# The block boundary between two layers taken out: second layer's first batch prepared inside the first layer's last batch, last output norm inside the second layer's first steps

### What is the reference?

```python
# layer 0
h = relu(layernorm(x))
q, k, v = h @ Wq.T + bq, h @ Wk.T + bk, h @ Wv.T + bv          # split into 4 heads
scores = clip(q k^T / 8, -10, 10); scores = where(adj == 0, -10, scores)
attn = softmax(scores over each chunk of 256 keys)              # 8 chunks, contexts added
out = (sum over chunks of attn @ v) @ Wo.T + bo + h
x = x + layernorm(out) * gamma + beta
# layer 1
h = relu(layernorm(x))
q = h @ W                                                       # split into 4 heads
e = leaky_relu(q.a_src[:, None] + q.a_dst[None, :], 0.2)
attn = softmax(where(adj > 0, e, -9e15))
x = x + elu(attn @ q)
```

### What does the change do?

Both layers now share one block, and most tiles. A class `Shared` holds the tensors and semaphores that both use; layer-2 tiles become views of layer-1 buffers (`p` of the stacked q and k, `r` of the exponential tiles, `u` of `v`, the mask of the limits). The last batch of layer 1 also prepares batch 0 of layer 2, whose input `x1[0]` is long in DRAM: statistics and norm in its first 32 chunks, eight groups of transposes, sixteen projections by `W`, the maxima, exponentials and the row of source terms in its last 32. The addition of beta to the last batch's residual moves behind the last chunk; the output projection and the statistics of the last batch stay there. The second half of that norm (`last_shift`, `last_gain`) and the count of empty rows (`count_lone`) move into the first steps of layer 2's batch 0.

```diff
+    def project_second(t):                                  # PE, first layer
+        if t == 0:
+            pe.wait_ge(s.wa_step, 8)
+        pe.wait_ge(behind_free, j_pj + t + 1)
+        for kt in range(KT):
+            last = by_columns(pj[:, 0:FX], hT[:, kt, t * P:(t + 1) * P], wx[:, kt, :], kt == 0, kt == KT - 1)
+        last.then_inc(behind_ready, 1)
...
         for ch in range(CHUNKS):
             if ch + 2 < CHUNKS:
                 scores(ch + 2)
             if ch % 2:
                 total(ch // 2)
+            c = ch % C_PR
+            if ch >= CHUNKS - C_PR and c // NCH == PJ // NCH:
+                project_second(2 * (c - PJ))
             apply(ch)
             behind(ch)
+            if ch >= CHUNKS - C_PR:
+                second_layer(c)                             # project_second(2 * (c - PJ) + 1), row of r_c
+        make_mean()
         for g in range(G_WO):
+            if g == 0:
+                pe.wait_ge(inverse_ready, CHUNKS)
+            elif g == 1:
+                pe.wait_ge(s.mean_moved, 1)
+            else:
+                pe.wait_ge(behind_free, j_tail + g)
             wait_context(B - 1, g // 2)
-            pe.wait_ge(clipped, 2 + JC * CHUNKS)
-            pe.wait_ge(behind_free, j_wo(B - 1) + G_WO + G_QK + max(g, 1))
             project_context(g, tail_bank(g)).then_inc(behind_ready, 1)
...
+        def move_pj(t):                                     # DVE, first layer
+            dve.wait_ge(behind_ready, j_pj + t + 1)
+            nc.vector.tensor_copy(h[:, t, :], pj[:, 0:F])
+            nc.vector.tensor_copy(s.sd[:, t, :], pj[:, F:FX]).then_inc(behind_free, 1)
...
+        def last_gain(k):
+            post(B - 1, k, tail_bank(k)).then_inc(pair_done, 1)
...
-            for t in range(NT):                             # ACT, second layer
...
-            act.wait_ge(pool_step, 2)
-            make_rstd(0)
-            make_h(0)
-            for k in range(G_TR):
-                move_group(0, k, k % 2)
...
+        act.wait_ge(s.applied, s.all_applied)
         for hd in range(3):
             make_u(0, hd)
+        s.last_rstd()
+        make_u(0, 3)
+        s.last_norm()
         batches(act, batch)
...
                     for jt in range(NT):                    # DVE, second layer
-                        weigh(b, n, jt)
                         i = n * NT + jt
+                        if first and n == 0 and jt % (NT // M_IN) == 0:
+                            dve.wait_ge(mask_in[jt * M_IN // NT], 16)
+                        weigh(b, n, jt)
+                        if first:
+                            end_first_layer(i)              # last_shift at 1, last_gain(i - 2) at 2 to 9
+                            count_lone(i)                   # lone_b at 13, lone_c at 16
...
+                    if first:
+                        count_lone(n * NT + jt)             # PE, second layer: 64 matmuls at 9, turned at 13
...
+        sp.wait_ge(s.clipped, s.all_clipped)                # SP, second layer
+        load_mask(0)
+        sp.wait_ge(s_out, 16)
+        sp.wait_ge(s.applied, s.all_applied)
+        spread_s(0, (0,))
+        for k in range(1, M_IN):
+            load_mask(k)
+        spread_s(0, (1, 2, 3))
```

More of the change, by code:

```diff
@@ L40, in layer0, with first_layer @@
+first_inputs = []
+def layer0(nc, *inputs):
+    first_inputs[:] = inputs
+def first_layer(nc, s, w1, a1, s_dram, x, adjT, wqT, bq, wkT, bk, wvT, bv, bv_cols, woT, bo, gamma, beta, near, x1):
     B, N, F = x.shape
@@ new lines, in first_layer, with sb, sem @@
+    ctx_ = s.stack
+    def sb(name, shape, dt):
+        return ctx_.enter_context(nc.sbuf_tensor(name, shape, dt))
+    def sem(name):
+        return ctx_.enter_context(nc.semaphore(name))
+    limit, h, hT, v, ctxT, o, part = s.limit, s.h, s.hT, s.v, s.ctxT, s.o, s.part
+    stacks = s.stacks[:].rearrange("p (k n) -> p k n", k=4)
+    kh_st, kl_st, q_st = [stacks[:, k, :].bitcast(F16).rearrange("p (a n) -> p a n", a=2) for k in range(3)]
+    k_hi, k_lo = [stacks[:, 3, k * N // 2:(k + 1) * N // 2].bitcast(F16) for k in range(2)]
@@ new lines, in first_layer @@
+    q_hi, q_lo = [s.halves[:, k * N // 2:(k + 1) * N // 2].bitcast(F16) for k in range(2)]
+    e = s.tiles[:, 0:SLOTS * 2 * IW].rearrange("p (k a n) -> p k a n", k=SLOTS, a=2)
+    both = s.tiles[:, SLOTS * 2 * IW:].rearrange("p (k a n) -> p k a n", k=2, a=2)
+    xr = sb("a_xr", [P, RING, 2, F], F32)
+    wq, wk = [s.wqk[:, k * 2 * F:(k + 1) * 2 * F].rearrange("p (k f) -> p k f", k=KT) for k in range(2)]
+    wv, wo = s.wv, sb("a_wo", [P, KT, F], F32)
+    bq_c, bk_c = sb("a_bq", [P, PAIRS], F32), sb("a_bk", [P, PAIRS], F32)
@@ new lines, in first_layer @@
+    den, pj = s.bank[:, 6, :], s.bank[:, 7, :]
+    FX = F + 8
+    wx = s.wqk[:, 0:KT * FX].rearrange("p (k f) -> p k f", k=KT)
+    wa = s.wv[:, 0, :].rearrange("p (h d) -> p h d", h=4)
+    a_r = s.wv[:, 1, 0:2 * D]
+    last_x = s.hT[:].rearrange("p k n -> p (k n)").rearrange("p (t f) -> p t f", t=NT)
+    weights_in = sem("a_weights_in")
+    adj_in = [sem(f"a_adj_in{k}") for k in range(STAGES)]
+    mask_built = sem("a_mask_built")
+    limit_made = sem("a_limit_made")
+    near_stored = [sem(f"a_near_stored{k}") for k in range(NEAR)]
@@ new lines, in first_layer @@
+    const_ready = sem("a_const_ready")
+    x_begun = [sem(f"a_x_begun{k}") for k in range(X_IN)]
+    last_ready = sem("a_last_ready")
+    last_stored = s.last_stored
+    last_x_in = sem("a_last_x_in")
+    x_in = sem("a_x_in")
+    xr_in = [sem(f"a_xr_in{k}") for k in range(RING)]
+    o_in = sem("a_o_in")
+    beta_added = sem("a_beta_added")
+    pair_done = sem("a_pair_done")
+    x1_stored = sem("a_x1_stored")
+    stats_made = sem("a_stats_made")
+    waited = s.waited
+    mv_ready = sem("a_mv_ready")
@@ new lines, in stack_behind, with batch @@
+            load_pairs(4, G_WO)
+        def batch(b, first, nxt):
+            if first:
+                sp.wait_ge(group_free, G_TR + 4)
+            else:
+                sp.wait_ge(behind_free, j_wo(b) - G_V - G_QK + 1)
+            sp.dma_start(h[:], rows_of(x, b + 1) if nxt else rows_of(x1, 0)).then_inc(x_in, 16)
+            if not first:
+                for k in range(RING):
+                    load_ring(b, k)
+            stack_behind(2 * JC * b * C_PR, j_qk1(b, first) + G_QK, b)
+            if not nxt:
+                sp.dma_start(wx[:, :, 0:F], w1.rearrange("(k p) n -> p k n", p=P)).then_inc(s.w1_in, 16)
+                sp.dma_start(a_r, a1.rearrange("(a n) -> a n", a=1).broadcast_to([P, 2 * D])).then_inc(s.w1_in, 16)
+            if first:
+                sp.wait_ge(mask_built, 2 * NT)
+            else:
+                sp.wait_ge(out_ready, b)
+                sp.dma_start(rows_of(x1, b - 1), o[:]).then_inc(x1_stored, 16)
+                sp.wait_ge(x1_stored, 16 * b)
+            sp.dma_start(o[:], rows_of(x, b)).then_inc(o_in, 16)
+            if nxt:
+                stack_behind(JC * (2 * b + 1) * C_PR, j_qk0(b, first) + G_QK, 0)
@@ new lines, in _ @@
+        sp.wait_ge(group_free, 4 + G_TR + G_QK)
+        stack_k(slice(0, N // 2), k_begun)
+        stack_q(slice(0, 3 * IW), q_begun)
+        stack_k(slice(N // 2, N), k_stacked)
+        stack_q(slice(3 * IW, N), q_stacked)
+        batch(0, True, True)
+        for b in range(1, B - 1):
+            batch(b, False, True)
+        batch(B - 1, False, False)
+        sp.wait_ge(behind_free, j_tail + 1)
+        sp.wait_ge(s.h_summed, KT)
+        sp.dma_start(last_x, rows_of(x, B - 1)).then_inc(last_x_in, 16)
@@ new lines, in _, with add_tiles, add_part, add_bias @@
+        sp.wait_ge(s.prep_free, s.G_PREP)
+        sp.dma_start(s_dram, s.s_rows[:]).then_inc(s.s_out, 16)
+    @block.gpsimd
+    def _(pool):
+        pool.sem_inc(both_ready, 3)
+        pool.memset(ident[:], 0.0).then_inc(pool_step, 1)
+        pool.memset(ones[:], 1.0).then_inc(const_ready, 1)
+        pool.memset(eps_c[:], EPS).then_inc(pool_step, 1)
+        pool.wait_ge(pool_step, 2)
+        pool.affine_select(out=ident[:], in_=ident[:], compare_op=ALU.not_equal, fill=1.0, base=0,
+                           pattern=[[-1, P]], channel_multiplier=1).then_inc(const_ready, 1)
+        pool.wait_ge(weights_in, 208)
+        def add_tiles(ch):
+            s = slot(JC * ch)
+            pool.wait_ge(den_made, ch // 2 + 1)
+            pool.wait_ge(p_ready, JC * (ch + 1))
+            nc.gpsimd.tensor_tensor(both[:, ch % 2, :, :], e[:, s, :, :], e[:, s + 1, :, :],
+                                    ALU.add).then_inc(both_ready, 1)
+        def add_part(ch):
+            pool.wait_ge(normed, ch + 3)
+            if ch % NCH > 1:
+                pool.wait_ge(*added(ch - 1))
+            nc.gpsimd.tensor_tensor(columns(ch), columns(ch), part[:, ch % 2, :], ALU.add).then_inc(ctx_added, 1)
+        def add_bias(b, k):
+            rows = o[:, 2 * k:2 * k + 2, :]
+            pool.wait_ge(o_ready, b * NT + 2 * k + 2)
```

(299 more changed lines are left out.)

2108 lines of the change are left out of this document (909 added, 1199 removed).

### What does the profiler show before the change?

The page is one execution under the profiler, slowest core; times in us unless marked ns, Lnnn a source line. Parts: engine busy times, 40 slices in busy tenths (PEclk is TensorE's granted clock), DMA queues, the critical chain, the costliest instruction groups (busy, mean ns, idle before and its releaser), DMA issues. The chain is left out here.

```text
span 4255.2 us, 110443 instructions
## 1 busy us (share of the span) xinstructions
PE 4077.0 (96%) x48140; PEld 1510.3 (35%) x48140; DVE 3359.2 (79%) x3642; ACT 2560.8 (60%) x4338; POOL 1946.6 (46%) x1109
## 2 busy tenths in 40 slices
PE   6999999999999999999999995899999999999998
PEld 2334334334334334334334332333333333333332
DVE  7776776776776776776776775689898989989898
ACT  6886886886887887887887886332323232222310
POOL 1787787787787787787787794000000000000000
PEclk9999999999999999999999998899999999999999
DMA  7012022022022022022022022202122121202021
GB/s 282 19 34 59 23 62 59 22 64 59 22 63 59 22 64 59 22 63 59 22 63 59 21 63 83 71 21 86 51 55 68 33 82 30 81 21 81 21 66 25
DMA packets 261506, 235.76 MB, mean 55 GB/s; under 512 B 141856, under 2 KB 230304, under 8 KB 254880
## 3 DMA queue, kind: packets, MB, share of 16 engines
q1 hardware_dynamic: 261024, 228.70, 18.6%
HBM read 140.31 MB, written 38.01 MB: 42 GB/s over the span
## 5 line engine op out<-in xcount | busy, mean ns | idle before, releaser
L326 POOL TENSOR_TENSOR a_both<-a_e 128x1024 f32<-128x1024 f32 x512 | 1222.5, 2388 | 649.6 <-PE a_den L795 482.6
L1291 DVE SCALAR_TENSOR_TENSOR b_p<-b_r,b_q,b_mask 128x2048 f32<-128x2048 f32 x512 | 1184.4, 2345 | 132.8 <-PE b_den L1480 123.0
L405 ACT ACTIVATE a_e<-a_e 128x1024 f32<-128x1024 f32 x1024 | 1056.7, 1055 | 279.2 <-DVE a_e L562 265.2
L562 DVE SCALAR_TENSOR_TENSOR a_e<-a_sc,a_limit 128x1024 f32<-128x1024 f32 x1024 | 1201.5, 1215 | 22.9 <-PE a_sc L726 21.9
L785 PE MATMUL a_num<-a_e,a_v 128*32 128x512 f32 x8192 | 973.1, 593 | 28.3 <-DVE a_part L575 20.9
L1476 PE MATMUL b_num<-b_p,b_u 128*32 128x512 f32 x8192 | 978.1, 595 | 17.2 <-DVE b_p L1291 17.2
L726 PE MATMUL a_sc<-a_q_st,a_kh_st 128*32 128x512 f16 x8192 | 811.4, 380 | 18.7 <-DVE a_e L562 14.0
L726 PE MATMUL a_sc<-a_q_st,a_kl_st 128*32 128x512 f16 x8192 | 809.9, 379 | 0.0
L1107 POOL PARTITION_ALL_REDUCE b_top<-b_dmax x8 | 3.0, 372 | 1377.4 <-DVE b_dmax L1280 1325.8
L575 DVE TENSOR_TENSOR a_part<-a_num,a_part 128x512 f32<-128x512 f32 x448 | 308.9, 690 | 400.9 <-ACT a_part L429 399.2
L429 ACT ACTIVATE a_part<-a_den 64x512 f32<-64x512 f32 x1024 | 605.6, 591 | 25.3 <-POOL a_ctxT L334 5.1
(11 more groups left out here) (134 smaller groups left out, 2884.1 us busy)
## 6 DMA issues: line engine op xcount, KB each, us to landing
b_r<-s_rows SPq DMA_DIRECT2D x32, 1024.0 KB, 6.5
a_kh_st<-a_k_hi SPq DMA_DIRECT2D x128, 128.0 KB, 2.3
a_kl_st<-a_k_lo SPq DMA_DIRECT2D x128, 128.0 KB, 2.3
a_h<-x SPq DMA_DIRECT2D x8, 2048.0 KB, 9.1
a_o<-x SPq DMA_DIRECT2D x8, 2048.0 KB, 8.4
b_hv<-x SPq DMA_DIRECT2D x32, 512.0 KB, 5.8
b_xr<-x SPq DMA_DIRECT2D x32, 512.0 KB, 4.2
out<-b_xr SPq DMA_DIRECT2D x32, 512.0 KB, 3.8
```

Source lines behind the costliest of these rows:

```text
L326: nc.gpsimd.tensor_tensor(both[:, ch % 2, :, :], e[:, s, :, :], e[:, s + 1, :, :], ALU.add).then_inc(both_ready, 1)
L405: nc.scalar.activation(tile, tile, ACT.Exp, scale=float(D) ** -0.5).then_inc(p_ready, 1)
L562: nc.vector.scalar_tensor_tensor(e[:, slot(at), :, :], sc[:, 2 * (jt % 2):2 * (jt % 2) + 2, :], -EDGE, spread(limit[:, jt % NT, ib * IW:(i ...
L1291: nc.vector.scalar_tensor_tensor(p[:, jt % PB, :], r[:, n, :], q[:, n, jt:jt + 1], mask[:, jt, :], ALU.max, ALU.mult).then_inc(p_ready, 1)
```

### How fast was the old version?

| | |
|---|---|
| time, median of 3 runs | 4259.91 us (4255.98 to 4260.97) |
| the profiled execution's own time | 4256.97 us |
| its span on the core | 4255.2 us |
| PE busy over the span | 4077.0 us (96%) |
| DVE busy | 3359.2 us (79%) |
| ACT busy | 2560.8 us (60%) |
| POOL busy | 1946.6 us (46%) |
| mean granted TensorE clock | 0.991 of full speed |

### What was predicted before the run?

The prediction took the passage between the layers to be bound by one engine after the other. It summed 75 - 7 - 11 = 57 us saved, so 4260 - 57 = 4203 us, range 4188 to 4222 us.

### Faster or slower?

The edit saved 0.83% of the run time.

The changed kernel takes 4222.85 us (median of 4 runs, 4221.74 to 4223.91); beside it the kernel before took 4259.55 us (4 runs). The ratio is 0.9917 with a 95% interval of 0.9904 to 0.9931, so the change saves 36.7 us.

A forecast was written before the change was run, and what follows sets the result against it.

The forecast's parts named there:

- The passage: Between the layers, from aggregated statistics to the second layer's first tile: that tile starts some 75 us earlier, 4 us tail included.
- The last 32 chunks: Last batch of layer 1: added TensorE work lengthens them to near 152 us, GpSimd loses beta additions; 7 us charged.
- The same term, TensorE's part: Last 32 chunks of layer 1: TensorE gains sixteen projections, 14.45 us, and about 5 us of transposes; 7 us charged.
- The first 32 chunks: Last batch of layer 1: they stay near the 158 us that TensorE fills already; nothing charged.
- The first steps of layer 2: VectorE, already full, gains eight `last_gain` pairs; 11 us charged, with the count of empty rows falling into TensorE's idle time.
- The way to a slower kernel: Last 32 chunks: sixteen projections each stall TensorE about 5 us, losing 80 us, ending near 4276 us; slower by over 0.2%: 0.02.

### Why was the prediction half right?

The main cause of the measured 36.7 us is the passage between the layers: from the last clip of layer 1 to the first tile of weights of layer 2 it fell from 106.2 to 29.4 us, 76.8 us, because statistics, norm, transposes and projections of the second layer's first batch no longer stand in it, nor the block's end and the reloading. Of this, 42.9 us were given back in the chunks ahead of the passage and in the steps behind it.

- **The passage: right.** The prediction read 75 us from the 80 us between the aggregated statistics and the first tile, less 4 us for the mean that ScalarE moves first. Measured: 76.8 us; the first tile begins 0.1 us behind the statistics, and the way from the last clip to them grew by 3.2 us (26.0 to 29.2).
- **The last 32 chunks: the step that failed.** The prediction charged 7 us, from TensorE's added work against its idle time, and took GpSimd to be relieved, since it loses the beta additions. Measured: 25.8 us. More than half of it comes from a term that the sum did not have: the maximum over partitions now stands between two additions that the attention needs. With a plain copy in its place that stretch fell by 13.8 us and the kernel from 4222.85 to 4207.96 us. The instruction is busy for 0.39 us, and GpSimd stands still for 6.1 us ahead of it and 9.4 us behind it; TensorE waited 13.2 us at one point. In the old place the same instruction had waited 5.6 us as well, in plain sight in the chain of waits of the kernel before:

```profile
2683.50 5.56 issue
2689.07 0.39 POOL b_top L1107
2689.48 0.07 DVE b_top_g L1285
```

Only further maxima followed it there, so a way back to additions was never taken and could not be seen. VectorE used the result 0.02 us after the 0.39 us were over, so the 9.4 us behind the maximum in the changed kernel are not the maximum still being worked out. Why they are so long stays open; with the residual's 2 MB load moved out of them they were 7.2 us, and the kernel took 4220.69 us.

- **The same term, TensorE's part: too small.** Without the stall the stretch is still 12.0 us longer than before (151.1 against 139.1), where 7 us were charged. TensorE's work grew by 18.1 us (144.22 against 126.09), near the 19.5 us of the prediction, but 6.9 us of its 13.0 us of idle time stayed, where the prediction left some 2.5 us. So added work lengthened the stretch by two thirds of its own length. GpSimd was relieved as the prediction had it: in the kernel before TensorE waited for it eight times in this stretch, and with the plain copy not once. What stayed is mostly short waits for VectorE. The waits for GpSimd in the kernel before, then the two largest waits with the plain copy (engine, line, waited for: us in total, times, longest):

```profile
PE a_den L795 <- POOL a_both L326: 8.1, 8, 1.5
PE s_bank L937 <- DVE s_part L682: 2.6, 5, 0.8
PE s_bank L878 <- DVE s_tiles L669: 2.3, 2, 1.2
```

Leaving the sixteen projections and VectorE's copies of them out as well took 8.6 us off, for 12.7 us of TensorE work; the 3.4 us that remain are put down to transposes, reductions and small steps, which were not tried one by one.

- **The first 32 chunks: missed.** Nothing was charged for the statistics and the norm of the second layer's first batch, since TensorE already filled that stretch; the stretch grew by 3.8 us, with VectorE at 123.15 us of work (118.24 before) and ScalarE at 128.78 (120.55). Which of the two delays it was not tried.
- **The first steps of layer 2: right in kind, a little small.** 11 us were charged for the eight gain and beta pairs, as work of an already full VectorE, and none for the count of empty rows, which was to fall into TensorE's idle time. Measured: 13.3 us over the first 32 steps, of which 11.5 us are VectorE's work (95.79 against 84.31) and the rest idle time in short pieces; VectorE waited for TensorE nowhere there, so the count seems to have cost little or nothing. With the norm back in front the steps are 9.2 us shorter, but still 4.1 us longer than before the change: TensorE's idle time in them falls from 8.7 to 2.5 us, so the count is no longer hidden, and VectorE waits 3.1 us for TensorE behind it. Hiding the norm brought 5.3 us of the gain (4228.16 against 4222.85 us).
- **The way to a slower kernel**, each projection stalling TensorE by 5 us on the shared bank, did not come: leaving out all sixteen together with VectorE's copies saved 8.6 us.

In sum 57 us were forecast and 36.7 came. By the profiled spans, which differ by 33.9 us, the forecast is missed by 23 us: 18.8 in the last 32 chunks, 3.8 in the first 32, 2.3 in the first steps, 1.0 ahead of all that and -1.8 and -1.0 in the passage and the rest, with everything rounded to a tenth and against forecasts rounded to a microsecond.

The 6 us ahead of the maximum could have been priced beforehand, from the 5.56 us in the kernel before. Its configuration instructions and the first call behind them stand in the view of the maximum's line, for the changed kernel:

```profile
L433 POOLq MODIFY_POOL_CONFIG  x2: 23/23/23, 2592.6 to 2592.6; - x2
L433 POOL PARTITION_ALL_REDUCE s_top<-s_dmax x1: 388/388/388, 2598.5 to 2598.5; - x1
```

From 2592.6 to 2598.5 us is 5.9 us. The Trainium skill, in "GPSIMD Engine Reference", Instruction dispatch, states that the first call of a freshly loaded routine costs about 6 us more; the trace agrees. By that figure alone, as an estimate, the term would have been about 6 us. The kernel lost 13.8 us in that stretch: of the 15.8 us between GpSimd's two additions the way back, 9.4 us, is the larger part.

### What carries over to other kernels?

When work is moved behind another stage, its busy time is not its price: look, engine by engine, at what stands behind it in the new place. An instruction can have a cost on its far side that the old place hid, because nothing followed it there. In this kernel the maximum over partitions, 0.39 us of work, took 15.8 us of GpSimd between two ordinary additions of a pipelined loop; in the kernel before, behind all of them, it had 5.56 us ahead of it and no way back. Other places and other custom instructions were not tried. Idle time of an almost full engine, spread over short waits, takes up only a part of the work put into it: here a third.

### What did the hardware show?

- After a maximum over partitions (0.39 us), the next ordinary GpSimd addition began 9.36 us later although its data were there, 7.21 us with a 2 MB load moved out of that time; with a plain copy in the instruction's place it began at once. In the kernel with the norm in front, which left the maximum as it was, the gaps were 5.89 us ahead of it and 9.48 us behind it.
- While TensorE waited 13.2 us for GpSimd, its granted clock fell from 1.00 to 0.50 of full speed (1.2 GHz), and the first eight matmuls behind the wait took 1.94 us where eight had taken 1.04 us before it.
- The configuration (two instructions) stands at 2592.6 us in the changed kernel and again at 2810.9 us, at the second layer's first own maximum; GpSimd had gone back to additions in between. In the kernel before it stands once for all eight maxima, with no additions between them. Both fit that a return to additions makes it necessary anew, which was not tried by itself. The views of the second layer's line, changed kernel first, then the kernel before:

```profile
L1303 POOLq MODIFY_POOL_CONFIG  x2: 11/11/11, 2810.9 to 2810.9; - x2
L1107 POOLq MODIFY_POOL_CONFIG  x2: 11/11/11, 2683.5 to 2683.5; - x2
L1107 POOL PARTITION_ALL_REDUCE b_top<-b_dmax x8: 370/370/384, 2689.1 to 4017.5; - x8
```
